# Planes compared from two 16-bit tensors, and the scaling divided anew over three engines

### What does this kernel compute?

```python
x = x + conv(ln_c(x))           # per image: sim = relu(xn^T xn)**2; out = sim applied to (W x + b)
t = tokens(x)                   # 4096 x 128
u = ln_t(t)
h = u @ W_gat                   # 16 features: 4 heads x 4 experts
e = leaky_relu(a_src[src] + a_dst[dst])          # over 524,288 edges and self loops
alpha = softmax of e over the edges of each dst
agg = segment_sum(h[src] * alpha, dst) + b_gat
scores = layernorm(agg, gamma, beta).reshape(4096, 4, 4).mean(1)
g = softmax over the two best of the 4 scores, 0 elsewhere
out = t + sum_e g[:, e] * (gelu(u @ W1[e] + b1[e]) @ W2[e] + b2[e])
```

### What does the change do?

The planes of a half set come from six comparisons of two bf16 tensors, values against plane numbers, where there were 64 comparisons with a constant. Chunks 0 and 1 are scaled by VectorE, 2 to 5 by ScalarE, 6 by ScalarE (two experts) and VectorE (two), and 7 by ScalarE, GpSimd and VectorE; before, 0 to 3 were ScalarE's, 4 and 5 were ScalarE's and GpSimd's, and 6 and 7 were divided over three engines. The counts, relayouts, exponentials and one store stand elsewhere in the orders of TensorE, ScalarE and VectorE, and TensorE does 12 extra transposes of the identity before the last two chunks.

```diff
+EARLY_V = range(2)
-EARLY = range(4)
+EARLY = range(2, 6)
 LATE = range(3 * GT // (CH // P), J)          # chunks 6 and 7
+        plane_no = sb("plane_no", [P, HB, RUN], BF16)      # plane_no[p, j, k] = j, made once by GpSimd at the start
...
         def scaled_by(act_takes, j):
-            if j in EARLY:
-                return ()
-            if j in LATE:
-                return (0,) if act_takes else (1,)
-            return (0, 2) if act_takes else (1, 3)
+            if j == LATE[0]:
+                return (0, 1) if act_takes else ()
+            return (0,) if act_takes else (1,)
...
# GpSimd, after the 128 gathers
-            for j in range(len(EARLY), J):
+            for j in LATE[1:]:
                 ...
# TensorE
-            experts(1, 0, 3)
+            experts(1, 0, 2)
             ...
             count_hot(0)
-            experts(1, 3)
+            experts(1, 2)
             experts(2)
-            experts(3, 0, 2)
             count_hot(1)
-            experts(3, 2)
-            experts(4)
+            experts(3)
             count_hot(2)
             ...
-            with pe.Fori(5, J) as j:
+            with pe.Fori(4, J) as j:
                 experts(j)
             for j in range(J):
                 n = EXPERTS - 1 if j in LATE else EXPERTS
+                if j in LATE:
+                    if j == LATE[0]:
+                        pe.wait_ge(s_lastvar, 1)
+                        for _ in range(12):
+                            mm(bank[MIX_BANKS[J - 1]][:, 0:P], ident[:, :], ident[:, :], start=True, stop=True)
+                    pe.wait_ge(s_mixv, LATE.index(j) + 1)
+                if j in EARLY_V:
+                    pe.wait_ge(s_mixve, j + 1)
-                if j in EARLY:
-                    pe.wait_ge(s_mixe, j + 1)
+                elif j in EARLY:
+                    pe.wait_ge(s_mixe, j - EARLY[0] + 1)
                 else:
-                    pe.wait_ge(s_mixa, j - len(EARLY) + 1)
-                    pe.wait_ge(s_mixp, j - len(EARLY) + 1)
-                if j in LATE:
-                    pe.wait_ge(s_mixv, LATE.index(j) + 1)
+                    pe.wait_ge(s_mixa, j - LATE[0] + 1)
+                    if j > LATE[0]:
+                        pe.wait_ge(s_mixp, j - LATE[0])
# ScalarE: scale_early(j, q) also waits for s_tr, j - ACCS + 1, where j >= ACCS
             outputs(1)
-            hidden(2, 1, 2)
             relayout(0)
-            hidden(2, 2, EXPERTS)
+            hidden(2, 1, 3)
+            weights(0)
+            hidden(2, 3, EXPERTS)
             hidden(3, 0, 1)
             outputs(2)
-            weights(0)
             hidden(3, 1, EXPERTS)
+            outputs(3)
+            relayout(1)
             hidden(4, 0, 1)
-            outputs(3)
-            hidden(4, 1, 3)
-            relayout(1)
-            hidden(4, 3, EXPERTS)
-            outputs(4)
             weights(1)
-            hidden(5, 0, 3)
+            hidden(4, 1, EXPERTS)
             ...                                  # flag, own_exp(), finish_exp(0)
+            hidden(5, 0, 1)
+            outputs(4)
+            hidden(5, 1, 3)
+            finish_gate(0)
             hidden(5, 3, EXPERTS)
             hidden(6, 0, 1)
             outputs(5)
+            relayout(2)
             hidden(6, 1, 2)
-            finish_gate(0)
-            relayout(2)
+            scale_early(2, 0)
+            weights(2)
             hidden(6, 2, 3)
-            scale_early(0, 0)
+            scale_early(2, 1)
             hidden(6, 3, EXPERTS)
-            scale_early(0, 1)
-            weights(2)
+            finish_exp(1)
             hidden(7, 0, 1)
             outputs(6)
             ...
# of ScalarE's quarters of chunks (j, q), new: (2,2) (2,3) (3,0) before outputs(7); then
+            scale_early(3, 1)
             scale_early(3, 2)
             scale_early(3, 3)
-            scale(4)
-            scale(5)
+            scale_early(4, 0)
+            scale_early(4, 1)
+            scale_early(4, 2)
+            relayout_last(0)
+            scale_early(4, 3)
+            scale_early(5, 0)
+            weights_last(0)
+            finish_exp(2)
+            scale_early(5, 1)
+            scale_early(5, 2)
+            scale_early(5, 3)
             last_std()
             finish_gate(2)
# VectorE
-            def one_hots_lo(r, j0=0, j1=HB):
+            def one_hots(out, a, r):
+                v = a[:, r * OC:(r + 1) * OC].rearrange("p (c b k) -> p c b k", c=HC, k=RUN)
+                n = 22
+                for c in range(HC):
+                    for b in range(0, OP // RUN, n):
+                        last = V.tensor_tensor(out[:, b:b + n, c], v[:, c, b:b + n].unsqueeze(2).to_broadcast([P, n, HB, RUN]),
+                                               plane_no[:, :, :].unsqueeze(1).to_broadcast([P, n, HB, RUN]), ALU.is_equal)
+                return last
+
+            def one_hots_lo(r):
                 if r:
                     dve.wait_ge(s_hist, r + 1)
-                for j in range(j0, j1):
-                    pause(j, V.tensor_scalar(plane(oh_lo, j), values(lo_b, r), float(j), None, ALU.is_equal))
+                one_hots(oh_lo, lo_b, r)
 
             def one_hots_hi(r):
                 if r == 0:
                     dve.wait_ge(s_var2, J)
-                for j in range(HB):
-                    last = V.tensor_scalar(plane(oh_hi, j), values(hi_b, r), float(j), None, ALU.is_equal)
-                    if j < HB - 1:
-                        pause(j, last)
-                last.then_inc(s_oh, 1)
+                one_hots(oh_hi, hi_b, r).then_inc(s_oh, 1)
...
+            def scale_early(j):
+                dve.wait_ge(s_gate, gates_of(j))
+                dve.wait_ge(s_Y, QT * (j + 1))
+                ts = slice(QT * j, QT * (j + 1))
+                for e in range(EXPERTS):
+                    last = V.tensor_tensor(acc[j][:, e], Y[:, ts, e * C:(e + 1) * C], gate[:, ts, e:e + 1].to_broadcast([P, QT, C]), ALU.mult)
+                last.then_inc(s_mixve, 1)
...
             gates(0)
+            scale_early(0)
+            scale_early(1)
             logits(2)
...
             store(0)
             store(1)
+            store(2)
             dve.wait_ge(s_d, done[0])
             logits_last(0)
...
-            for j in range(2, J):
+            for j in range(3, J):
                 store(j)
```

More of the change, by code:

```diff
@@ L258, in build @@
         d_count, d_z, d_prod, d_feat = d_key, d_dst, d_tmp[:, 0:HN], d_tmp[:, HN:2 * HN]
+        plane_i = prod[:, :, :, :].rearrange("p u e n -> p (u e n)")[:, 0:HB * RUN].bitcast(I32).rearrange("p (j k) -> p j k", k=RUN)
         d_ad, d_m, d_den = (sb(f"d_t{i}", [P, HEADS]) for i in range(3))
@@ L339, in build @@
         s_lastvar, s_laststd = sem("last_variance_ready"), sem("last_deviation_ready")
+        s_mixve = sem("early_scaled_by_dve")
         s_mixe = sem("early_scaled_by_act")
@@ L373, in build @@
         block = ctx.enter_context(nc.Block())
-        CONSTS = 23
+        CONSTS = 25
         WEIGHTS = 11
@@ L516, in _ @@
             nc.gpsimd.iota(t_i[:, :], [[1, T]], base=0, channel_multiplier=0).then_inc(s_const, 1)
-            pool.wait_ge(s_const, 11)
+            nc.gpsimd.iota(plane_i, [[1, HB], [0, RUN]], base=0, channel_multiplier=0).then_inc(s_const, 1)
+            pool.wait_ge(s_const, 12)
             nc.gpsimd.affine_select(out=ident[:, :], in_=ident[:, :], compare_op=ALU.not_equal, fill=1.0, base=0,
@@ L521, in _ @@
             nc.gpsimd.tensor_copy(t_f[:, :], t_i[:, :]).then_inc(s_const, 1)
+            nc.gpsimd.tensor_copy(plane_no[:, :, :], plane_i).then_inc(s_const, 1)
             for j in range(1, EXPERTS):
@@ L524, in _ @@
                 nc.gpsimd.memset(above[:, j - 1, j:EXPERTS], 1.0).then_inc(s_const, 1)
-            pool.wait_ge(s_const, 20)
+            pool.wait_ge(s_const, 22)
             nc.gpsimd.tensor_tensor(center[:, :], ident[:, :], mean_m[:, :], ALU.subtract).then_inc(s_const, 1)
@@ L986, in scale_early @@
                 act.wait_ge(s_gate, gates_of(j))
+                if j >= ACCS:
+                    act.wait_ge(s_tr, j - ACCS + 1)
                 t = QT * j + q
@@ L1063, in _ @@
             outputs(5)
+            relayout(2)
             hidden(6, 1, 2)
-            finish_gate(0)
-            relayout(2)
+            scale_early(2, 0)
+            weights(2)
             hidden(6, 2, 3)
-            scale_early(0, 0)
+            scale_early(2, 1)
             hidden(6, 3, EXPERTS)
-            scale_early(0, 1)
-            weights(2)
+            finish_exp(1)
             hidden(7, 0, 1)
             outputs(6)
-            scale_early(0, 2)
+            scale_early(2, 2)
             hidden(7, 1, 2)
-            scale_early(0, 3)
-            finish_exp(1)
+            scale_early(2, 3)
             hidden(7, 2, 3)
-            scale_early(1, 0)
+            relayout_last(1)
+            finish_gate(1)
             hidden(7, 3, EXPERTS)
-            scale_early(1, 1)
```

(3 more changed lines are left out.)

### Where does the old version spend its time?

One profiled execution on the slowest core, in us unless ns is written; L12 is line 12 of the kernel. 1 busy time (PEld: TensorE's weight loads), 2 busy tenths in 40 slices (PEclk: granted clock), 3 DMA queues, 4 the chain that ended last, 5 costly groups with the idle time before them and its releaser, 6 DMA issues.

```text
span 387.2 us, 6675 instructions
## 1 busy us (share of the span) xinstructions
PE 350.0 (90%) x2050; PEld 235.2 (61%) x2050; DVE 314.1 (81%) x1345; ACT 232.8 (60%) x466; POOL 207.8 (54%) x227
## 2 busy tenths in 40 slices
PE   5989989999999999988999999999899839875966
PEld 3835455656565645545759576957856516674966
DVE  0399999999996999989980998999867745896782
ACT  3477858686868685643250456344636569993950
POOL 3132263545434230114877877777877777779050
PEclk9999999999999999996899999999999969996898
DMA  6950000000056000030011101110113101212004
GB/s 217 415 146 3 0 3 0 1 3 0 2 90 84 3 0 2 0 30 10 8 7 10 10 8 9 9 8 7 9 12 9 8 7 8 10 10 58 2 1 163
DMA packets 14522, 13.38 MB, mean 35 GB/s; under 512 B 8715, under 2 KB 12563, under 8 KB 14102
## 3 DMA queue, kind: packets, MB, share of 16 engines
q1 hardware_dynamic: 10390, 11.64, 10.8%
q0 software_dynamic: 4096, 1.32, 6.2%
HBM read 10.42 MB, written 2.52 MB: 33 GB/s over the span
## 4 chain that ended last, share of the span: by engine, by line
POOL 37%; DVE 36%; issue 15%; PE 6%; DMA 4%; POOLq 1%; ACT 1%; SPq 0%; DVEq 0%
POOL G L599 35%; DVE work L1192 6%; DVE work L1188 6%; DVE work L1130 6%; DVE work L1126 5%; POOL work L633 3%; DVE half_k L1126 2%; DVE work L1248 2%; PE bank L833 2%; DVE work L1381 1%; DMA work<-cold_d 1%; PE bank L649 1%; DVE work L1240 1%; PE bank L657 1%; PE bank L664 1%
## 5 line engine op out<-in xcount | busy, mean ns | idle before, releaser
L599 POOL DMA_INDIRECT G<-feat_d,slot_s x128 | 134.9, 1054 | 46.4 <-issue 38.7
L955 ACT ACTIVATE hid<-bank,b_sb 128x512 f32<-128x512 f32 x64 | 42.7, 692 | 65.3 <-PE bank L706 65.2
L706 PE MATMUL bank<-xc,w_sb 128*128 128x512 f32 (+1 forms) x128 | 65.1, 638 | 10.1 <-ACT hid L955 10.1
L718 PEld LDWEIGHTS bank<-w_sb,hid 128*128 128x128 f32 x512 | 62.4, 197 | 13.4 <-issue 10.7
L762 PE MATMUL bank<-work 128*128 128x512 f32 x128 | 66.4, 601 | 3.5 <-POOL work L540 1.8
L718 PE MATMUL bank<-w_sb,hid 128*128 128x128 f32 x512 | 64.3, 282 | 1.9 <-ACT hid L955 1.9
L919 ACT ACTIVATE work<-bank 128x512 f32<-128x512 f32 x64 | 38.3, 600 | 19.2 <-PE bank L754 18.4
L706 PEld LDWEIGHTS bank<-xc,w_sb 128*128 128x128 f32 x128 | 22.6, 200 | 33.5 <-ACT hid L955 20.7
L833 PE MATMUL bank<-ident,work 128*128 128x128 f32 x240 | 33.2, 308 | 10.4 <-ACT work L989 7.4
L1349 DVE TENSOR_SCALAR work<-both_b 128x264 bf16<-128x264 bf16 x192 | 33.1, 347 | 11.6 <-PE bank L728 10.8
L924 ACT ACTIVATE work<-work 128x512 f32<-128x512 f32 x64 | 40.1, 628 | 0.0
(11 more groups left out here) (236 smaller groups left out, 581.2 us busy)
## 6 DMA issues: line engine op xcount, KB each, us to landing
work<-in_L_ffn_edge_index SPq DMA_DIRECT2D x2, 2048.0 KB, 14.0
x_sb<-in_x SPq DMA_DIRECT2D x4, 512.0 KB, 14.8
G<-feat_d,slot_s POOLq DMA_INDIRECT x128, 2.9
out<-x_sb SPq DMA_DIRECT2D x8, 256.0 KB, 2.0
work<-cold_d SPq DMA_DIRECT2D x8, 192.0 KB, 4.7
w_sb<-in_L_ffn_W SPq DMA_DIRECT2D x1, 512.0 KB
w_sb<-in_L_ffn_W SPq DMA_DIRECT2D x2, 256.0 KB
feat_d<-F SPq DMA_DIRECT2D x1, 280.0 KB, 6.8
```

The source lines that it names most:

```text
L599: pool.indirect_dma_start(out=G[:, g * S + i, :], out_offset=None, in_=feat_d[:, :], in_offset=bass.IndirectOffsetOnAxis(ap=slot_s[:, g, i ...
L706: mm(bank[f][:, :], w1_sb[:, e, f * P:(f + 1) * P], xc[:, bass.ds(j * CH, CH)], start=True, stop=True).then_inc(s_hid, 1)
L718: last = mm(bank[2 + q][:, (e - 1) * C:e * C], hid[:, (e - 1) % 2, f, q * P:(q + 1) * P], w2_sb[:, e - 1, f, :], start=False, stop=(e == E ...
L955: A(hid[:, e % 2, f, :], bank[f][:, :], ACT.Gelu, bias=b1_sb[:, e, f:f + 1]).then_inc(s_gelu, 1)
```

### How long did it take before?

| | |
|---|---|
| median of 3 runs | 387.25 us (385.63 to 388.12) |
| profiled execution, its own time | 388.94 us |
| its span in the trace | 387.2 us |
| mean granted TensorE clock | 0.96 |
| TensorE matmuls busy | 350.0 us (90%) |
| VectorE busy | 314.1 us (81%) |
| ScalarE busy | 232.8 us (60%) |
| GpSimd busy | 207.8 us (54%) |
| chain that ended last | GpSimd 37%, VectorE 36%, issue 15%, TensorE 6%, DMA 4% |

### Faster or slower?

Slower: a run takes 1.4% more time than it did.

The changed kernel takes 392.76 us (391.71 to 394.80) against 387.69 us (385.63 to 389.67): 1.014 times as long, 95% interval 1.0104 to 1.0176. It is slower by some 5 us, where 376.5 us was forecast.

A forecast was written before the change was run, and what follows sets the result against it. It took the GpSimd gather queue, then 34 us of work behind the last gather, as the bound. Gains of 4 + 2.5 + 0.5 + 2 + 0.5 = 9.5 us gave about 378 us; fewer TensorE stalls, 376.5 us, 80% range 370 to 384.

The forecast's parts named there:

- What binds the kernel: From 178 us on: the queue of 128 GpSimd gathers, ending at about 352 us, then 34 us of work the last releases.
- The length of the planes: VectorE's six half sets of comparisons: 9.2 us each instead of 11.3 us, 55 us in all instead of 67 us.
- The strongest way to the other side: VectorE's comparisons at 17.6 us a half set add 38 us; time near 392 us; slower by over 1% had chance 0.08.
- I expect the new comparisons to disturb it as little as those: GpSimd's gathers beside VectorE's planes: about 48 gain 0.13 to 0.19 us each, at least 6 us, 4 us counted.
- Earlier counts and relayouts also take stalls from TensorE: TensorE, before the tail: fewer stalls move the time from about 378 us to a likeliest 376.5 us.
- The tail: Work around the last gates: deviation 2.5 us, GpSimd not scaling beside VectorE 0.5, earlier last transposes 2, TensorE's clock 0.5.
- the 0.5 us for the extra transposes: TensorE in the tail: the extra transposes may keep its clock up, gaining 0.5 us.

### Why was the prediction wrong?

The forecast was 376.5 us, faster; measured was 392.8 us, slower by 5 us. The main cause is the new orders of TensorE and ScalarE: ScalarE now waits, ahead of the experts' activations, for things that the shorter plane sets don't bring earlier. TensorE's experts then end 10.4 us later (350.8 us against 340.4 us), and so do the transposes that the stores ahead of the last logits wait for; the last gather no longer sets the end. With TensorE's and ScalarE's old orders put back in the middle, and all else of the change kept, the kernel took 387.25 us instead of 392.76 us. The new planes alone cost the kernel before 3.3 us.

Step by step, each kernel against the next, it is +3.3 us for the planes, -3.6 us for the new division and the rest of the tail on top of them, and +5.5 us for the orders. These are differences of medians from different rounds; with each set against the kernel before as measured in its own rounds they are +3.3, -4.2 and +5.9 us. That they add up to the whole is so by construction, and in another sequence each would be another number.

- **What binds the kernel: right for the kernel before, and not carried on.** The prediction named the gather queue and the work behind it. It put a part of the gathers' gain down as lost where ScalarE comes late or VectorE waits for the third store, but didn't ask whether another engine would take over altogether. In the changed kernel ScalarE's last relayout starts at 360.6 us without waiting for a gather, 7 us later than before, and VectorE waits for TensorE ahead of the third store until 361.7 us.
- **The length of the planes: right.** 9.2 us a half set were estimated, 9.25 us measured. The strongest way to the other side, one element per 1.04 ns with 17.6 us a half set, did not occur; that its 392 us lies next to the measured 392.8 us is luck.
- **"I expect the new comparisons to disturb it as little as those": this step failed.** The gathers were to go faster, which was to give 4 us. The step took the pace found in a window of f32 work for that beside comparisons of 1.54 us; most of VectorE's operations there were far shorter (60 in 17.2 us). The gathers went at 1.54 us each, slower than the 1.42 us beside the old comparisons. The new planes alone made the kernel before 3.3 us slower (390.85 us against 387.54 us), and the gather queue 2.2 us longer. With comparisons of 2.28 us the pitch rose to 2.27 us and the kernel took 405.0 us. For such comparisons what counts is how long one VectorE instruction is, not how many elements there are.
- **"Earlier counts and relayouts also take stalls from TensorE": this step failed, with the largest error.** It was to bring 1.5 us and cost 5.5 us or slightly more. In the changed kernel ScalarE waits 4.48 us at the first relayout for gathers that land at the same time as before, TensorE 2.95 us at the third count for its planes, and ScalarE 4.00 and 2.70 us at the flag and the exponential behind it for VectorE, which reaches them no earlier, since its logits of the second group wait for gathers too. Up to the last expert TensorE is idle 17.3 us against 11.0 us before, and needs 5.3 us more for the same matmuls, as the first ones behind a long wait run at down to half speed (3.78 us for four instead of 1.88 us). With the old planes and the new orders and division the kernel took 402.7 us, its experts ending at 360.8 us.
- **The loss isn't one wait.** The 4.2 us that TensorE waits at the first relayout are there with the new planes and the old orders too (4.3 us), and the experts ended at 340.8 us. With the new planes, the new division and the old orders TensorE was idle 14.5 us, only 2.8 us less than in the changed kernel, and its matmuls took 5 us less (154.3 us against 159.3 us); so more of the loss lies in slow matmuls than in idle time, as far as one profiled execution of each can say. With only the flag's wait moved back the kernel took 393.3 us: the 6.4 us at 290 us went, and 12.0 us at 319 us came. With the last relayout and the third store moved, 393.4 us. Which of the early places costs how much of the 5.5 us stays open; only all of them together were put back.
- **The tail: right in mechanism, somewhat too large in size.** The terms came to 5.5 us. The deviation no longer comes late (2.85 us before, none after) and the last transposes start 2.6 us behind the gates instead of 4.4 us. The new division and the rest of the tail gave 3.6 us (390.85 us to 387.25 us), or 4.2 us with each set against its own rounds; which of the terms was too large was not taken apart. Whether the 0.5 us for the extra transposes came is open: the last 48 matmuls took 7.22 us before and after, and in other kernels with the extra transposes 5.6 us and 8.4 us.

### What carries over to other kernels?

Before an order is tightened because one producer got shorter, look up for each moved wait what ends it last: here it was gathers, or VectorE, which had itself waited for gathers. An in-order engine that waits earlier for the same event only passes the wait on to the engine it feeds. Where gathers are issued from GpSimd, look up their pitch beside VectorE's instructions before these are fused: here a few long ones saved VectorE 4 us a set and cost the kernel 3 us, and longer ones cost it 17 us, while the many short ones that they replaced had slowed the gathers too. Price each part of a change on the kernel before and on the kernel after: here the planes cost 3.3 us on the kernel before, while the orders and the division without the short sets that they were set to cost 15 us.

### What did the runs show of the hardware?

The issue of an indirect gather on GpSimd keeps step with VectorE's instructions. With VectorE idle its pitch is 1.25 us; beside two-tensor bf16 comparisons of 1.54 us it is 1.54 us, and beside those of 2.28 us it is 2.27 us, at the same number of elements. Nearly all gathers beside them end 0.90 us behind the start of the next comparison, at either length. The Trainium skill, page "SBUF — State Buffer", section "SBUF: two separate sides", describes a pair of ports that VectorE and GpSimd share as an exclusive lock held for a whole instruction, and names VectorE operations with two SBUF inputs against GpSimd ones that read SBUF. The runs agree with a lock of that kind, for a VectorE operation that reads two 16-bit tensors. Beside short f32 operations, those of two tensors among them taking 0.49 us, the pitch was 1.25 us or little more, and 1.51 us once (341.9 to 349.8 us of the kernel before).

Beside the old comparisons of about 0.18 us, which had a wait after every eighth, the pitch was 1.42 us, and eight of them took 11.33 / 8 = 1.42 us. In the trace of the kernel before all 42 gathers that lie fully beside them end 0.07 to 0.09 us behind the start of the first comparison after such a wait, and so do the 42 in the changed kernel with the old planes. So a gather got its turn once per eight comparisons, at the wait; what the pitch would be without the waits was not measured.

TensorE's first matmuls behind a long wait mostly ran at half speed, the lower of its two clocks: in the changed kernel four took 3.78 us behind waits of 6.39 us and 2.75 us, and 1.88 us without a wait. Behind waits of 0.58 and 1.13 us four took 1.98 us in the kernel before. The length of the wait isn't all: with the old planes and the new orders four took 1.98 us behind a wait of 2.75 us. The granted clock was 1.00 in stretches without waits and 0.83 to 0.87 in those with long ones.
